# The weights' block sums on VectorE, one ScalarE copy ahead of two others, one x load on GpSimd's queue

### Which function is being tuned?

```python
w = L0_cond_weights[itok]                        # 32 samples, one 64x64 matrix each
h = einsum('bct,bcd->bdt', x, w)                 # x: 32 x 64 x 512, so h has 2048 tokens of 512
# Wg, Wu: 4096 x 512, Wd: 512 x 4096; 4-bit codes times a float scale per block of 32
gate = h @ Wg.T
up = h @ Wu.T
inter = (tanh(0.7978845608028654 * (gate + 0.044715 * gate ** 3)) * gate * 0.5 + gate * 0.5) * up
out = x + inter @ Wd.T
```

### What does the change do?

The four operations of `sums` leave GpSimd's program and enter VectorE's, each set behind the second turn of its pair and kind (in even units from 2 on one operation further, behind `inter_lo(u, C22)`). In unit 2, ScalarE copies product 6 from its PSUM banks ahead of the gelu of C11 and of both `down_hi` operations, where it stood behind all three. The load of x tiles 0 and 1 leaves SyncE's queue and is issued by GpSimd, ahead of its gathers.

```diff
@@ -340,7 +340,6 @@
             sp.wait_ge(who_first_held, 1)
             for b in (8, 10):
                 load_mix(sp, nc.sync, b)
-            load_x(nc.sync, 0)
             load_scales(GATE)
             load_scales(UP)
             load_scales(DOWN)
@@ -367,6 +366,7 @@
                                channel_multiplier=1).then_inc(chan_made, 1)
             pool.wait_ge(chan_made, 2)
             nc.gpsimd.iota(behind[:, :], [[1, P]], base=0, channel_multiplier=-1).then_inc(behind_made, 1)
+            load_x(nc.gpsimd, 0)
 
             def gather(t, gathered):
                 pool.indirect_dma_start(
@@ -386,23 +386,6 @@
                     codes[:, :, c * 256:(c + 1) * 256].bitcast(F16).rearrange("p t (b i) -> p t b i", i=HP),
                     scale_now[:, kind, c * 16:(c + 1) * 16].unsqueeze(1).unsqueeze(3).to_broadcast([P, 2, 16, HP]),
                     ALU.mult).then_inc(w_row_done, 1)
-
-            def sums(i, kind):
-
-                a1, a2 = (col(i, kind, c).rearrange("p (a k r) -> p k a r", k=KC, r=R) for c in range(2))
-                s = [w_sum[:, n].rearrange("p k (a r) -> p k a r", r=R) for n in range(4)]
-                done = 4 * (2 * (i - 1) + kind)
-                pool.wait_ge(w_col_done, piece(i, kind, 1) + 1)
-                if done:
-
-                    pool.wait_ge(w_hi_done, half(i, GATE, 3) if kind == UP else half(i - 1, UP, 3))
-                    pool.wait_ge(w_lo_done, half(i, GATE, 3) if kind == UP else half(i - 1, UP, 3))
-                nc.gpsimd.tensor_tensor(s[0], a2[:, 0:2], a2[:, 2:4], ALU.add).then_inc(w_sum_done, 1)
-                nc.gpsimd.tensor_tensor(s[2], a1[:, 0:2], a2[:, 0:2], ALU.subtract).then_inc(w_sum_done, 1)
-                pool.wait_ge(w_sum_done, done + 1)
-                nc.gpsimd.tensor_tensor(s[1], s[0], a1[:, 0:2], ALU.subtract).then_inc(w_sum_done, 1)
-                pool.wait_ge(w_sum_done, done + 3)
-                nc.gpsimd.tensor_tensor(s[3], a1[:, 2:4], s[1], ALU.subtract).then_inc(w_sum_done, 1)
 
             def weights_lo(i, kind):
                 hi, lo = w_hi[:, i % 2, kind], w_lo[:, i % 2, kind]
@@ -461,7 +444,6 @@
                     down_lo(0, 0)
                     down_lo(0, 1)
                 elif u == 1:
-                    sums(1, GATE)
                     hidden_lo(1, B12)
                     hidden_lo(1, B22)
                     hidden_lo(0, T1)
@@ -471,7 +453,6 @@
                     weights_lo(1, GATE)
                     hidden_lo(0, T3)
                     hidden_lo(0, T4)
-                    sums(1, UP)
                     weights_lo(1, UP)
                     scale(1, DOWN, 0)
                     scale(1, DOWN, 1)
@@ -483,7 +464,6 @@
                     if u == 2:
                         for which in (T1, T2, T3, T4):
                             hidden_lo(1, which)
-                    sums(i, GATE)
                     if u > 2:
                         weights_lo(i, GATE)
                     scale(i, UP, 0)
@@ -491,7 +471,6 @@
                     if u == 2:
                         weights_lo(i, GATE)
                 elif i < PAIRS:
-                    sums(i, UP)
                     weights_lo(i, UP)
                     scale(i, DOWN, 0)
                     scale(i, DOWN, 1)
@@ -654,16 +633,19 @@
                 even = u % 2 == 0
                 keep_product(u, 1)
                 if u == 2:
-                    down_hi(1, 0)
+                    keep_product(u, 6)
                 gelu(u, C11)
                 if u == 2:
-                    down_hi(1, 1)
+                    down_hi(1, 0)
                 if u == 3:
                     weights_hi(i, GATE, 3)
                 if more and not even:
                     weights_hi(i, UP, 1)
-                keep_product(u, 6)
+                if u > 2:
+                    keep_product(u, 6)
                 inter_hi(u, C11)
+                if u == 2:
+                    down_hi(1, 1)
                 if more and not even:
                     weights_hi(i, UP, 2)
                 keep_product(u, 7)
@@ -770,6 +752,23 @@
                     source = w_row[:, c, :].rearrange("p (a r k) -> p a k r", k=KC, r=R)
                     to = w_col[:, n % 4, :].rearrange("p (a k r) -> p a k r", k=KC, r=R)
                 nc.vector.transpose(to, source).then_inc(w_col_done, 1)
+
+            def sums(i, kind):
+
+                a1, a2 = (col(i, kind, c).rearrange("p (a k r) -> p k a r", k=KC, r=R) for c in range(2))
+                s = [w_sum[:, n].rearrange("p k (a r) -> p k a r", r=R) for n in range(4)]
+                done = 4 * (2 * (i - 1) + kind)
+                dve.wait_ge(w_col_done, piece(i, kind, 1) + 1)
+                if done:
+
+                    dve.wait_ge(w_hi_done, half(i, GATE, 3) if kind == UP else half(i - 1, UP, 3))
+                    dve.wait_ge(w_lo_done, half(i, GATE, 3) if kind == UP else half(i - 1, UP, 3))
+                nc.vector.tensor_tensor(s[0], a2[:, 0:2], a2[:, 2:4], ALU.add).then_inc(w_sum_done, 1)
+                nc.vector.tensor_tensor(s[2], a1[:, 0:2], a2[:, 0:2], ALU.subtract).then_inc(w_sum_done, 1)
+                dve.wait_ge(w_sum_done, done + 1)
+                nc.vector.tensor_tensor(s[1], s[0], a1[:, 0:2], ALU.subtract).then_inc(w_sum_done, 1)
+                dve.wait_ge(w_sum_done, done + 3)
+                nc.vector.tensor_tensor(s[3], a1[:, 2:4], s[1], ALU.subtract).then_inc(w_sum_done, 1)
 
             def largest_h(j, k):
                 dve.wait_ge(h_full_done, TILES * j + 2 * k + 2)
@@ -938,6 +937,7 @@
             hidden_lo(1, B21)
             turn(1, GATE, 0)
             turn(1, GATE, 1)
+            sums(1, GATE)
             difference_of(0, T1)
             difference_of(0, T2)
             inter(0, C12)
@@ -963,6 +963,7 @@
             inter_lo(1, C21)
             add_down(0, 5)
             turn(1, UP, 1)
+            sums(1, UP)
             shift(1, DOWN, 0)
             shift(1, DOWN, 1)
             mask(1, DOWN)
@@ -1002,6 +1003,7 @@
                     scale_units(i, GATE)
                 elif more:
                     turn(i, UP, 1)
+                    sums(i, UP)
                 add_down(u - 1, 2)
                 inter_lo(u, C11)
                 if u == 2:
@@ -1023,6 +1025,8 @@
                 if more and even:
                     turn(i, GATE, 1)
                 inter_lo(u, C22)
+                if more and even:
+                    sums(i, GATE)
                 inter(u, C21)
                 add_down(u - 1, 5)
                 if more and not even:
```

### What did one profiled run look like?

The page is one execution under the profiler, slowest core; times in us unless marked ns, Lnnn a source line. Parts: engine busy times, 40 slices in busy tenths (PEclk is TensorE's granted clock), DMA queues, the critical chain, the costliest instruction groups (busy, mean ns, idle before and its releaser), DMA issues.

```text
span 966.9 us, 12596 instructions
## 1 busy us (share of the span) xinstructions
PE 954.9 (99%) x4518; PEld 445.9 (46%) x4518; DVE 740.6 (77%) x950; ACT 376.0 (39%) x542; POOL 419.0 (43%) x369
## 2 busy tenths in 40 slices
PE   7999899999999999999999999999999999999998
PEld 7744344444444444444444444444444444444443
DVE  4979987777868778686877868687776868778546
ACT  2572443343334334343433333444333343433321
POOL 5468683452616344261534527144351724536000
PEclk9999999999999999999999999999999999999999
DMA  7501101110100111011011101101110010100013
GB/s 197 103 12 17 20 13 18 18 12 12 24 12 13 16 21 13 12 21 15 13 12 23 14 12 17 20 13 12 17 19 12 13 24 13 12 1 0 1 44 131
DMA packets 143216, 23.90 MB, mean 25 GB/s; under 512 B 138482, under 2 KB 138482, under 8 KB 143154
## 3 DMA queue, kind: packets, MB, share of 16 engines
q1 hardware_dynamic: 142290, 22.60, 13.3%
q0 software_dynamic: 384, 0.39, 0.2%
q10 hardware_dynamic: 480, 0.10, 0.1%
HBM read 18.87 MB, written 4.19 MB: 24 GB/s over the span
## 4 chain that ended last, share of the span: by engine, by line
PE 92%; DVE 2%; ACT 2%; issue 2%; DMA 1%; SPq 0%; DVEq 0%; ACTq 0%
PE bank L1081 30%; PE bank L1082 30%; PE bank L1083 30%; PE bank L1065 2%; DMA acc<-x 1%; DVE acc L871 1%; DVE shifted L727 0%; ACT hidden L519 0%; ACT split L581 0%; DVE w_col L772 0%; ACT hidden L522 0%; ACT hidden L512 0%; DVE part L860 0%; ACT part L560 0%; DVE h_full L835 0%
## 5 line engine op out<-in xcount | busy, mean ns | idle before, releaser
L1081 PE MATMUL bank<-hidden,w_hi 128*128 128x512 f16 x888 | 337.6, 380 | 2.8 <-ACT part L560 2.5
L1082 PE MATMUL bank<-hidden,w_hi 128*128 128x512 f16 x888 | 337.5, 380 | 0.0
L1083 PE MATMUL bank<-hidden,w_lo 128*128 128x512 f16 x888 | 337.3, 380 | 0.0
L871 DVE SCALAR_TENSOR_TENSOR acc<-bank,down_unit,acc 128x512 f32<-128x512 f32 x256 | 189.6, 741 | 83.6 <-PE bank L1083 82.3
L1081 PE MATMUL bank<-w_down,split 128*128 128x512 f16 x512 | 194.0, 379 | 0.0
L1082 PE MATMUL bank<-w_down,split 128*128 128x512 f16 x512 | 194.0, 379 | 0.0
L1083 PE MATMUL bank<-w_down,split 128*128 128x512 f16 x512 | 194.0, 379 | 0.0
L572 ACT ACTIVATE part<-part,gate_unit 128x512 f32<-128x512 f32 x90 | 64.7, 719 | 240.7 <-DVE part L848 240.7
L1081 PEld LDWEIGHTS bank<-hidden,w_hi 128*128 128x128 f16 x888 | 87.0, 98 | 114.6 <-ACT part L560 12.0
L1083 PEld LDWEIGHTS bank<-hidden,w_lo 128*128 128x128 f16 x888 | 87.1, 98 | 105.4 <-issue 1.1
L848 DVE TENSOR_TENSOR part<-bank,part 128x1024 f32<-128x1024 f32 x90 | 109.1, 1213 | 34.2 <-PE bank L1083 32.8
(11 more groups left out here) (98 smaller groups left out, 808.9 us busy)
## 6 DMA issues: line engine op xcount, KB each, us to landing
acc<-x SPq DMA_DIRECT2D x8, 512.0 KB, 5.0
packed<-L_ffn_gate_W_packed SPq DMA_DIRECT2D x64, 64.0 KB
packed<-L_ffn_up_W_packed SPq DMA_DIRECT2D x64, 64.0 KB, 2.0
packed<-L_ffn_down_W_packed SPq DMA_DIRECT2D x64, 64.0 KB, 2.3
out<-acc SPq DMA_DIRECT2D x16, 256.0 KB, 2.0
scales<-L_ffn_gate_scales SPq DMA_DIRECT2D x64, 4.0 KB
scales<-L_ffn_up_scales SPq DMA_DIRECT2D x64, 4.0 KB, 2.0
scales<-L_ffn_down_scales SPq DMA_DIRECT2D x64, 4.0 KB, 2.2
```

The source lines that it names most:

```text
L871: nc.vector.scalar_tensor_tensor(tile, down_bank(k), down_unit[:, u % 2:u % 2 + 1], tile, ALU.mult, ALU.add).then_inc(acc_done, 1)
L1081: nc.tensor.matmul(ps, a_hi, b_hi, start=(opens and n == 0), stop=False, skip_group_check=True)
L1082: nc.tensor.matmul(ps, a_hi, b_lo, start=False, stop=False, skip_group_check=True)
L1083: made = nc.tensor.matmul(ps, a_lo, b_hi_for_lo, start=False, stop=(n == len(terms) - 1), skip_group_check=True)
```

### How fast was the old version?

| | before |
|---|---|
| time, median of 3 runs (range) | 968.74 us (968.3 to 969.22) |
| profiled execution: its own time, its span | 968.65 us, 966.9 us |
| TensorE matmul, busy | 954.9 us (99%) |
| VectorE, busy | 740.6 us (77%) |
| ScalarE, busy | 376.0 us (39%) |
| GpSimd, busy | 419.0 us (43%) |
| TensorE busy from 0 to 10 us, and from 10 to 20 us | 5.03 us, 9.07 us |
| TensorE busy from 90 to 110 us (20 us) | 17.27 us |
| TensorE busy from 170 to 900 us (730 us) | 730.00 us |
| TensorE busy from 900 to 967 us (67 us) | 63.63 us |
| VectorE busy from 70 to 110 us (40 us) | 37.60 us |
| VectorE busy from 170 to 400 us (230 us) | 177.00 us |

### What did the forecast say?

The prediction took TensorE to bound the kernel, with reachable gaps only at the start and unit 2. Its terms: 968.74 - 2.5 (copy) - 1.0 (x load) + 0.6 (sums) = 965.8 us, range 963.6 to 969.0.

### Did it help?

Run time went up by 1.1%.

The kernel became slower: 978.81 us (978.6 to 979.06) against 968.6 us (968.3 to 969.22) for the kernel before in the same comparison, a ratio of 1.0108 with a 95% interval of 1.0096 to 1.0119.

What follows compares the result with a forecast made beforehand.

Steps and rivals of the forecast that it cites:

- I count 2.5 us back: Unit 2: with the copy of product 6 first, it waits for the product alone; 2.5 of TensorE's 2.73 us idle return.
- Sets ahead of it ... cost 0.6 us: Sums ahead of VectorE's inter of 100.10 us, just in time for unit 2's matmuls, cost 0.6 us, partly repaid by GpSimd.
- No work moved between other engines can shorten it: Steady part, 170 to 900 us: TensorE is busy for 730.00 of 730 us, so moving other engines' work cannot shorten it.
- the freer GpSimd: Relieved of the sums, GpSimd partly repays the sets ahead of VectorE's inter; no separate size, within the 0.6 us cost.
- I count 1.0 of the 1.5 us: Start: x tiles 0 and 1 loaded some 3 us earlier by GpSimd; 1.0 us won of the gap before TensorE's fifth tile.
- this contention: Start: the earlier x load may bring more contention for the first tile and take some of the gain; no size given.
- The named way to a slower kernel: Units 1 to 3: VectorE, held in unit 3 by lo parts (some 2 us) and sums, falls behind; TensorE waits 5 us; 970.9 us.

### Why was the prediction wrong?

The prediction was 965.8 us, faster; the measured time is 978.81 us against 968.6 us.

**The main cause.** In even units the four sums of the gate weights were set on VectorE ahead of `inter(u, C21)` and the sixth down add of the unit before. The eighth down tile on TensorE needs the bank that this add frees, so VectorE's time there is TensorE's. In unit 2 this cost 6.9 us at that tile, the clock fell to 1.2 GHz during the wait and cost 2.5 us more, and in 13 later even units 0.26 us each were lost, 3.4 us together. With the same operations moved behind that add, still on VectorE, the kernel took 970.87 us; with unit 2's set alone moved, 973.86 us; with the sums left on GpSimd and the rest of the change kept, 971.07 us. So the sums' place cost some 8 us, and the two other parts of the change, from which 3.5 us were expected, gave nothing: 971.07 us against 968.12 us for the kernel before in the same comparison.

**"I count 2.5 us back", at unit 2: the step that failed first.** ScalarE's copy of product 6 was put first, and the idle time of TensorE ahead of it was counted as won. TensorE did gain 2.7 us there. But the prediction did not ask what else TensorE would need soon behind it. In the kernel before, the sixth add was over at 125.28 us (124.54 + 0.74) and its matmul started at 125.60 us, so VectorE was only 0.3 us ahead. The gap at product 6 hid that second limit. With the copy order and the x load changed and the sums left on GpSimd, TensorE waited 3.05 us for this add and the gain was gone.

**"Sets ahead of it ... cost 0.6 us": the term that was mis-sized.** The prediction counted 1.2 to 1.8 us of VectorE for a set of four sums, and 0.6 us of TensorE for the sets ahead of unit 2. The price of one set was right in a steady unit: 1.47 us (186.59 to 188.06 us). In unit 2 it was not: 3.38 us, as the first operation of the set took 2.33 us beside a subtraction of GpSimd. What failed above all was the place: the prediction looked at the two sets in unit 1, ahead of unit 2's first banks, and those cost 0.8 us, but 0.45 us of lo weights came back. It did not follow the third set, in unit 2, to the operations behind it. There VectorE's add ended 4.37 us later than before, 3.38 us of it the set, and TensorE came 2.83 us earlier: 4.37 + 2.83, less 0.26 us of slack, is the 6.94 us lost.

**"No work moved between other engines can shorten it", from 170 to 900 us.** True, but a TensorE that is busy for 730.00 of 730 us says nothing on how near the next limit is. The sixth add and the eighth tile's first matmul in a steady even unit, before the change:

```profile
180.17 0.75 DVE L871 SCALAR_TENSOR_TENSOR acc<-bank,down_unit,acc 128x512 f32<-128x512 f32 x1
182.58 0.38 PE L1081 MATMUL bank<-w_down,split 128*128 128x512 f16 x1
```

The same unit after the change, VectorE and one operation of GpSimd:

```profile
183.36 1.16 POOL L394 TENSOR_TENSOR w_lo<-w_col,w_hi 128x512 f16<-128x512 f32 x1 [8.53 <-ACT w_hi L517]
183.93 1.14 DVE L859 SCALAR_TENSOR_TENSOR part<-part,inter_unit 128x512 f32<-128x512 f32 x1 [0.68 <-ACT part L551]
...
186.59 0.43 DVE L766 TENSOR_TENSOR w_sum<-w_col 128x256 f32<-128x256 f32 x1
...
188.06 0.74 DVE L859 SCALAR_TENSOR_TENSOR first<-first,inter_unit,bank 128x512 f32<-128x512 f32 x1
188.72 0.75 DVE L870 SCALAR_TENSOR_TENSOR acc<-bank,down_unit,acc 128x512 f32<-128x512 f32 x1
```

and the weight load that waits for it:

```profile
189.52 0.10 PEld L1085 LDWEIGHTS bank<-w_down,split 128*128 128x128 f16 x1 [0.60 <-DVE acc L870]
```

VectorE was idle for a fifth of the stretch from 170 to 900 us, and still the add came too late at this place. Before, it was over 1.66 us ahead of its matmul. After, it comes 1.87 us later, counted from TensorE's progress: 1.47 us are the set, and 0.40 us come from the `inter` ahead of it, which took 1.14 us in place of 0.75 us. A subtraction of GpSimd ran beside that `inter`; before, GpSimd was idle then and made the lo weights only behind its sums. It is the same in all 13 units. With the gate sums behind the add that `inter` still took 1.14 us, and nothing was lost; by these numbers the set alone would have fitted as well, though no run shows that. So the freer GpSimd, which the prediction took for a help, had a share in the loss.

**"I count 1.0 of the 1.5 us" at the start.** The x load, issued earlier at the start, did close the gap it was meant to close (1.5 to 0.45 us), but the first tile, which waits for a 16 KB matrix, began 1.6 us later. From 4.0 to 5.5 us the DMA engines moved 357 GB/s in place of 42; that this delayed the matrix is likely, but no run changed the x load alone. At the fifth tile TensorE was 0.3 us late, not 1.0 us early. The prediction had named this contention and given it no price.

**The named way to a slower kernel**, with 970.9 us, was VectorE's wait for lo parts in unit 3. That wait came (2.1 us, once) and cost nothing: TensorE's distance to the kernel before does not change there. This warning had the right engine and the wrong place.

**What stays open.** 0.99 us of the add's delay in unit 2 lie outside the set. Part of it goes with the earlier copy: VectorE's mask took 1.64 us there, beside a GpSimd subtraction (110.07 to 111.67 us), and 1.64 us with the sums left on GpSimd as well, but 0.68 us before the change and with the copy order put back. With that order back, the set began 0.45 us earlier. The other 0.54 us came with the moved sums, for with the sums left on GpSimd the add began 0.17 us earlier than before the change; no run took them apart further.

### To carry to other kernels

A bottleneck engine that is always busy does not tell what the others can carry: before work is put into an engine's program, follow the operations right behind that place to whoever waits for them, and read how long before its use each result is ready. A gap on the bottleneck is worth only the distance to its next limit, which the gap hides. Here the order cost more than the load: with the same 120 operations on VectorE the kernel took 978.81 us, and 970.87 us when 14 sets of them stood behind one add and not ahead of it. And an engine that is given less to do runs its other work earlier, beside other operations than before, which can become slower by it.

### What did the runs show of the hardware?

During a wait of some 3 us on TensorE its clock fell in some executions and not in others. With the sums left on GpSimd, the profiled execution waited 3.05 us, and its granted clock stayed at 1.00 from 110 to 140 us. With the gate sums behind the add it waited 3.38 us, and the granted clock was 0.50 from 127 to 129 us. With the sums left on GpSimd the one program took 968.29 and 968.65 us at a mean granted clock of 1.000, and 970.16 to 971.6 us at 0.996 to 0.998; but only the first of these has a trace, and four of 17 executions of the kernel before had a mean of 0.998 as well. After the 6.8 us wait of the changed kernel the clock was low in the profiled execution (matmuls 0.43 us apart for 5 us), and all four executions had a mean clock of 0.996 or 0.997.

One addition of 128x256 fp32 values (the first of each set) took VectorE 0.40 to 0.45 us in 28 of 30 cases and 2.33 us in unit 2, where it began at 124.87 us and ended at 127.20 us; GpSimd's run of four subtractions, begun at 117.63 us, ended at 126.92 us. With the sums put behind the add, the same operation took 1.03 us and ended, again, 0.3 us behind the end of GpSimd's run. The Trainium skill, "SBUF — State Buffer", section "Who interferes with whom", states that a VectorE instruction with two SBUF inputs contends with a GpSimd instruction that reads SBUF, and that this contention is an exclusive lock. These two ends agree with it, and the other three sums of the set, which ran when GpSimd was done, took 0.41 and 0.42 us.
